# Quantized feed-forward rewritten: rounding in two passes on two engines, tiles turned one turn ahead, two output banks

**Trace summary.** The page is one execution under the profiler, slowest core; times in us unless marked ns, Lnnn a source line. Parts: engine busy times, 40 slices in busy tenths (PEclk is TensorE's granted clock), DMA queues, the critical chain, the costliest instruction groups (busy, mean ns, idle before and its releaser), DMA issues. The chain is left out here.

```text
span 5869.3 us, 116457 instructions
## 1 busy us (share of the span) xinstructions
PE 4829.5 (82%) x39915; PEld 3016.9 (51%) x39915; DVE 3892.1 (66%) x8221; ACT 2704.2 (46%) x3488; POOL 1917.0 (33%) x1366
## 2 busy tenths in 40 slices
PE   5985999999999965179985699999999999997432
PEld 4663555555555534156653366555656655554212
DVE  5766777777777846757654566666666666663468
ACT  3442555555555532135442255555555555554220
POOL 1220000000000013334441366656666666664000
PEclk9996999999999977589987699999999999998765
DMA  2112222121212102187730344434434444431000
GB/s 61 60 42 58 54 55 53 49 59 37 72 38 71 33 4 57 34 180 166 164 78 1 86 102 104 103 99 105 103 98 104 102 103 103 104 98 26 4 0 14
DMA packets 318122, 423.14 MB, mean 72 GB/s; under 512 B 95109, under 2 KB 196362, under 8 KB 315530
## 3 DMA queue, kind: packets, MB, share of 16 engines
q1 hardware_dynamic: 316298, 409.38, 28.5%
q10 hardware_dynamic: 1280, 6.56, 0.5%
HBM read 160.55 MB, written 97.80 MB: 44 GB/s over the span
## 5 line engine op out<-in xcount | busy, mean ns | idle before, releaser
L1807 DVE TENSOR_REDUCE c_maxima<-c_psA 128x1 f32<-128x512 f32 (+1 forms) x3328 | 2075.2, 664 | 719.3 <-PE c_psA L1581 670.6
L1446 ACT ACTIVATE YT<-c_psS 128x1024 f32<-128x1024 f32 (+1 forms) x1664 | 1634.2, 1022 | 1294.9 <-PE c_psS L1607 640.1
L1581 PE MATMUL c_psA<-c_KS,c_QS 96*128 96x512 f32 (+1 forms) x4096 | 1251.6, 393 | 117.3 <-DVE c_KP L1784 51.4
L1362 POOL TENSOR_TENSOR c_sums<-c_sums,YT 128x1024 f32<-128x1024 f32 x448 | 1064.2, 2375 | 93.6 <-POOL c_sums L1362 77.2
L1581 PEld LDWEIGHTS c_psA<-c_KS,c_QS 96*128 96x128 f32 x4096 | 662.6, 192 | 543.5 <-issue 260.8
L1624 PE MATMUL c_psO<-YT,XO 128*32 128x256 f32 (+1 forms) x9984 | 770.9, 389 | 2.2 <-ACT YT L1446 1.8
L1611 PE MATMUL c_psS<-c_QS,c_KS 98*128 98x256 f32 (+1 forms) x3328 | 506.2, 290 | 7.9 <-issue 6.8
L1607 PE MATMUL c_psS<-c_QS,c_KS 98*128 98x512 f32 (+1 forms) x1664 | 495.7, 410 | 6.9 <-issue 6.6
L1611 PEld LDWEIGHTS c_psS<-c_QS,c_KS 98*128 98x128 f32 (+1 forms) x3328 | 444.0, 186 | 85.2 <-issue 41.8
L1624 PEld LDWEIGHTS c_psO<-YT,XO 128*32 128x32 f32 (+1 forms) x9984 | 234.4, 108 | 352.0 <-issue 240.5
L879 DVE TENSOR_REDUCE a_neg_max<-a_psA 128x2 f32<-128x512 f32 (+1 forms) x448 | 283.6, 685 | 115.0 <-PE a_psA L677 114.0
(11 more groups left out here) (288 smaller groups left out, 5961.9 us busy)
## 6 DMA issues: line engine op xcount, KB each, us to landing
c_KS<-c_KP SPq DMA_DIRECT2D x1536, 64.0 KB, 2.0
c_KS<-c_KP SPq DMA_DIRECT2D x768, 72.1 KB, 2.1
c_KS<-c_k_parts SPq DMA_DIRECT2D x48, 800.5 KB, 11.1
c_k_parts<-c_KP SPq DMA_DIRECT2D x16, 1601.0 KB
a_KS<-a_k_parts SPq DMA_DIRECT2D x48, 512.0 KB
a_QS<-a_q_parts SPq DMA_DIRECT2D x48, 512.0 KB
c_QS<-c_q_parts SPq DMA_DIRECT2D x192, 128.0 KB
c_q_parts<-c_QP SPq DMA_DIRECT2D x80, 256.0 KB
```

The lines of the kernel that those rows point to most:

```text
L1362: nc.gpsimd.tensor_tensor(sums[:, :, :], before, E[:, (k * KT + q) % ER, :, :], ALU.add).then_inc(added, 1)
L1446: nc.scalar.activation(E[0:n, (k * KT + kt) % ER, :, :], psS[0:n, (k * KT + kt) % SR, :, :], ACT.Exp, scale=scale).then_inc(exped, 1)
L1581: ins = mm(psA[:, slot, j * n:j * n + n], QS[0:MAX_AT, slot_q, g if small else 0, hh, qt * P:qt * P + P], KS[0:MAX_AT, slot_k, g if small ...
L1807: nc.vector.tensor_reduce(maxima[:, qt, heads[0]:heads[0] + len(heads), c], src, AX.X, ALU.max).then_inc(free[job[0]], 1)
```

**Old kernel.**

| what | value |
|---|---|
| time, median of 3 runs | 5863.87 us (5858.19 to 5867.48) |
| the profiled execution | time 5870.98 us, span 5869.3 us |
| TensorE, VectorE, ScalarE, GpSimd busy | 82%, 66%, 46%, 33% of the span |
| last feed-forward | from 5481 us to the end, 388 us |
| its weights | 5481 to 5504 us |
| its layer norm | 5504 to 5544 us |
| turning and up projections | 5544 to 5657 us |
| gate, sigmoid | 5657 to 5757 us |
| product | 5757 to 5810 us |
| down projection, output | 5810 to 5869.3 us |

**Task.**

```python
BLOCK = 32; W_BITS = 4; ACT_BITS = 16

def act_qdq(x):
    qmax = 2.0 ** (ACT_BITS - 1) - 1.0
    scale = jnp.maximum(jnp.max(jnp.abs(x)) / qmax, 1e-12)
    return jnp.clip(jnp.round(x / scale), -qmax - 1.0, qmax) * scale

def fixed_qdq_u16(x):
    scale = 1.0 / 65536.0
    return jnp.clip(jnp.round(x / scale), 0.0, 65535.0) * scale

def lpbq_dequant(w):
    O, I = w.shape
    qmax = 2.0 ** (W_BITS - 1) - 1.0
    wb = w.reshape(O, I // BLOCK, BLOCK)
    s = jnp.maximum(jnp.max(jnp.abs(wb), axis=-1, keepdims=True) / qmax, 1e-12)
    wq = jnp.clip(jnp.round(wb / s), -qmax - 1.0, qmax) * s
    return wq.reshape(O, I)

def last_feed_forward(x):        # called on layernorm(x), its result added to x
    x = act_qdq(x)
    up = act_qdq(x @ lpbq_dequant(w_up).T)
    gate = act_qdq(x @ lpbq_dequant(w_gate).T)
    sig = fixed_qdq_u16(jax.nn.sigmoid(gate))
    gate = act_qdq(gate * sig)
    o = act_qdq(gate * up)
    return o @ lpbq_dequant(w_down).T
```

**Change tried.** Only `quantized_ffn` changes.

- A quantization takes two passes: scale and add the rounding constant, then subtract it and multiply by the scale. The clips to the 16-bit range are gone; the sigmoid keeps its upper clip.
- In the gate stage ScalarE does the first pass of the sigmoid's rounding and both passes of the up half (which stays an integer, its scale applied in the product); in the product and output stages it does the first pass. VectorE does the gate's two passes one chunk ahead.
- The weights' blocks are quantized with operands spread over the blocks, on all 1,152 columns or 384 at a time. They come after the layer norm, whose statistics run one turn ahead.
- TensorE turns the tiles of the next turn between the gate and the up projection. `xT` has two halves, and gate and up banks come free apart.
- The output stage uses two PSUM banks (of `psH`), stores have a semaphore for each half, and VectorE places a turn's operand before it adds the previous turn's result.
- Hardware loops are unrolled.

In the diff, longer runs of removed lines are left out; they stand in the kernel above.

```diff
         raw = sb("raw", [P, 3, QB * P])
-        wscale = sb("wscale", [P, 3, 2, QB * P // WBLOCK])
+        wscale = sb("wscale", [P, 3, 2, NBLOCKS])
         wT = sb("wT", [P, 3, QB * P])
-        z = sb("z", [P, TI, C])
-        xT = sb("xT", [C, TW])
+        xT = sb("xT", [C, 2, TW])
         UP = sb("UP", [P, QB, N])
         GT = sb("GT", [P, QB, N])
         sig = r.YT[:, 0:2 * CH].rearrange("p (a n) -> p a n", a=2)
@@ -2427,18 +2428,19 @@
             r.QT[:, 0:2 * QB * TW].rearrange("p (a f n) -> p a f n", a=2, f=QB)
         peaks = sb("peaks", [P, 5, max(NI, NC)])
         peak = sb("peak", [P, 5, 4])
+        rounds = sb("rounds", [P, 2])
         rows_out = sb("rows_out", [P, 2, TI, C])
-        norm = Norm(nc, ctx, f"{name}_norm")
+        norm = [Norm(nc, ctx, f"{name}_norm{half}") for half in range(2)]
         psT = ps("psT", [P, TW])
         psH = ps("psH", [P, 2 * QB, TW])
...
+        (loaded, vec, w_ready, w_turned, w_kept, own_max, all_max, scaled, z_ready, turned, xt_ready, hidden, h_kept,
+         gate_ready, sigmoided, up_rounded, multiplied, silu_rounded, o_rounded, o_placed, down, added) = (
              sem(n) for n in (
...
+                 "loaded", "vector_order", "weights_ready", "weights_turned", "weights_kept", "own_max", "all_max",
+                 "scaled", "z_ready", "turned", "xt_ready", "hidden", "hidden_kept", "gate_ready", "sigmoided",
+                 "up_rounded", "multiplied", "silu_rounded", "product_rounded", "product_placed", "down", "added"))
+        act_made = sem("scalar_order")
+        stored = [sem("stored0"), sem("stored1")]
         def chunk(buf, k):
             return buf[:, :, :].rearrange("p f n -> p (f n)")[:, k * CH:k * CH + CH]
@@ -2450,18 +2452,17 @@
                     sp.dma_start(raw[:, n, :].rearrange("p (t c) -> p t c", t=QB),
                                  w[nm].rearrange("(t p) c -> p t c", p=P)).then_inc(loaded, 16)
                 sp.dma_start(raw[:, DOWN, :], w["down"]).then_inc(loaded, 16)
...
+                for i in range(NI):
+                    sp.wait_ge(added, i + 1)
+                    sp.dma_start(out[i * TW:i * TW + TW, :].rearrange("(t p) c -> p t c", p=P),
+                                 rows_out[:, i % 2, :, :]).then_inc(stored[i % 2], 16)
+                for half in range(2):
+                    sp.wait_ge(stored[half], 16 * (NI // 2))
             @block.gpsimd
             def _(pool):
-                with pool.Fori(0, NI) as i:
-                    norm.root(pool, r, i)
+                for i in range(NI):
+                    norm[i % 2].root(pool, r, i // 2)
                 for n, q in enumerate((Q_X, Q_GATE, Q_UP, Q_SILU, Q_PRODUCT)):
                     pool.wait_ge(own_max, n + 1)
                     nc.gpsimd.partition_all_reduce(peak[:, q, 1:2], peak[:, q, 0:1], P, RMAX).then_inc(all_max, 1)
@@ -2470,156 +2471,209 @@
             def _(dve):
                 order = Order(dve, vec)
...
+                def find_peak(q, n):
                     nc.vector.tensor_reduce(peak[:, q, 0:1], peaks[:, q, 0:n], AX.X, ALU.max).then_inc(own_max, 1)
+                def find_scale(q):
                     dve.wait_ge(all_max, q + 1)
                     order.link(nc.vector.tensor_scalar(peak[:, q, 2:3], peak[:, q, 1:2], 1.0 / QMAX, TINY, ALU.mult, ALU.max))
-                    order.link(nc.vector.reciprocal(peak[:, q, 3:4], peak[:, q, 2:3]))
-
+                    nc.vector.reciprocal(peak[:, q, 3:4], peak[:, q, 2:3]).then_inc(scaled, 1)
+                    dve.wait_ge(scaled, q + 1)
+                def add_round(dst, src, q):
+                    return nc.vector.tensor_scalar(dst, src, peak[:, q, 3:4], ROUND, ALU.mult, ALU.add)
+                def scale_rounded(dst, q):
+                    return nc.vector.tensor_scalar(dst, dst, ROUND, peak[:, q, 2:3], ALU.subtract, ALU.mult)
+                def magnitude(q, k, src, axes):
+                    return nc.vector.tensor_reduce(peaks[:, q, k:k + 1], src, axes, ALU.max, apply_absolute_value=True)
+                def tiles(i):
+                    return slice(i * TI, i * TI + TI)
+                order.link(nc.vector.memset(rounds[:, 0:1], ROUND))
+                order.link(nc.vector.memset(rounds[:, 1:2], -ROUND))
+                norm[0].statistics(order, r, r.X[:, tiles(0), :])
+                for i in range(NI):
+                    if i + 1 < NI:
+                        norm[(i + 1) % 2].statistics(order, r, r.X[:, tiles(i + 1), :])
+                    order.link(norm[i % 2].apply(dve, i // 2, r.A[:, tiles(i), :], r.X[:, tiles(i), :]))
+                    ins = magnitude(Q_X, i, r.A[:, tiles(i), :], AX.XY)
+                order.link(ins)
+                find_peak(Q_X, NI)
                 dve.wait_ge(loaded, 48)
+                blocks = raw[:, :, :].rearrange("p n (k e) -> p n k e", e=WBLOCK)
+                scale, inverse = (wscale[:, :, a, :] for a in range(2))
+                flat = raw[:, :, :].rearrange("p n m -> p (n m)")
+                order.link(nc.vector.tensor_reduce(scale, blocks, AX.X, ALU.max, apply_absolute_value=True))
+                order.link(nc.vector.tensor_scalar(scale, scale, 1.0 / WMAX, TINY, ALU.mult, ALU.max))
+                order.link(nc.vector.reciprocal(inverse, scale))
                 for n in range(3):
...
+                    ins = nc.vector.tensor_tensor(blocks[:, n, :, :], blocks[:, n, :, :],
+                                                  inverse[:, n, :].unsqueeze(2).to_broadcast([P, NBLOCKS, WBLOCK]), ALU.mult)
+                order.link(ins)
+                order.link(nc.vector.tensor_scalar(flat, flat, ROUND, 1.0, ALU.add, ALU.mult))
+                order.link(nc.vector.tensor_scalar(flat, flat, ROUND, WMAX, ALU.subtract, ALU.min))
+                for n in range(3):
+                    nc.vector.scalar_tensor_tensor(blocks[:, n, :, :], blocks[:, n, :, :], -WMAX - 1.0,
+                                                   scale[:, n, :].unsqueeze(2).to_broadcast([P, NBLOCKS, WBLOCK]),
+                                                   ALU.max, ALU.mult).then_inc(w_ready, 1)
+                find_scale(Q_X)
+                for i in range(NI + 1):
+                    if i < NI:
+                        z = r.A[:, tiles(i), :]
+                        order.link(add_round(z, z, Q_X))
+                        scale_rounded(z, Q_X).then_inc(z_ready, 1)
+                    if i > 0:
+                        for n, dst, q in ((0, GT, Q_GATE), (1, UP, Q_UP)):
+                            dve.wait_ge(h_kept, ((i - 1) * 2 + n + 1) * QB)
+                            ins = magnitude(q, i - 1, dst[:, :, (i - 1) * TW:i * TW], AX.XY)
+                order.link(ins)
+                find_peak(Q_GATE, NI)
+                find_peak(Q_UP, NI)
+                find_scale(Q_GATE)
+                find_scale(Q_UP)
+                def gate_of(k):
+                    g = chunk(GT, k)
+                    order.link(add_round(g, g, Q_GATE))
+                    scale_rounded(g, Q_GATE).then_inc(gate_ready, 1)
+                gate_of(0)
                 for k in range(NC):
...
+                    g, sg = chunk(GT, k), sig[:, k % 2, :]
+                    if k + 1 < NC:
+                        gate_of(k + 1)
+                    dve.wait_ge(gate_ready, k + 1)
                     dve.wait_ge(sigmoided, k + 1)
...
+                    order.link(nc.vector.tensor_scalar(sg, sg, ROUND, 65535.0, ALU.subtract, ALU.min))
+                    nc.vector.scalar_tensor_tensor(g, sg, 1.0 / 65536.0, g, ALU.mult, ALU.mult).then_inc(multiplied, 1)
                     dve.wait_ge(multiplied, k + 1)
...
+                    ins = magnitude(Q_SILU, k, g, AX.X)
+                order.link(ins)
+                find_peak(Q_SILU, NC)
+                find_scale(Q_SILU)
+                dve.wait_ge(up_rounded, NC)
                 for k in range(NC):
                     g, u = chunk(GT, k), chunk(UP, k)
...
+                    dve.wait_ge(silu_rounded, k + 1)
+                    order.link(scale_rounded(g, Q_SILU))
+                    order.link(nc.vector.scalar_tensor_tensor(g, u, peak[:, Q_UP, 2:3], g, ALU.mult, ALU.mult))
+                    ins = magnitude(Q_PRODUCT, k, g, AX.X)
+                order.link(ins)
+                find_peak(Q_PRODUCT, NC)
+                find_scale(Q_PRODUCT)
+                for i in range(NI + 1):
+                    if i < NI:
+                        dve.wait_ge(o_rounded, i + 1)
+                        scale_rounded(oT[:, i % 2, :, :], Q_PRODUCT).then_inc(o_placed, 1)
+                    if i > 0:
+                        dve.wait_ge(down, i)
+                        if i > 2:
+                            dve.wait_ge(stored[(i - 1) % 2], 16 * ((i - 1) // 2))
+                        nc.vector.tensor_add(rows_out[:, (i - 1) % 2, :, :],
+                                             psH[:, (i - 1) % 2, :].rearrange("p (t c) -> p t c", c=C),
```

(133 more changed lines are left out.)

21 lines of the change are left out of this document (removed).

**After the run.** Faster: a run takes 2.7% less time than it did.

The changed kernel takes 5705.69 us (median of 4 runs, 5701.58 to 5709.75), the kernel before 5865.67 us (4 runs, 5858.19 to 5867.52). The ratio is 0.9729, 95% interval 0.9714 to 0.9745. The profiled execution has a span of 5699.7 us.

What follows compares the result with a forecast made beforehand. The prediction took the last feed-forward's 388 us as bound by a three-engine chain where TensorE works and by VectorE in the gate; terms -55, -41, -14, -25 and -23 gave -158, to 5706 us, range 5690 to 5728.

Steps and rivals of the forecast that it cites:

- one chain through three engines: Last feed-forward before, stages with TensorE: each turn chains VectorE, TensorE and ScalarE; TensorE busy 69 of 113 us.
- VectorE sets the stages without TensorE: Last feed-forward before, gate stage: VectorE was put as busy 97 of 100 us.
- Turns and up projections: Stage with tiles turned ahead: 6.3 us a turn plus 8 us for cold start and tail, 58 us for 113: -55.
- TensorE is the limit: Turns and up projections: VectorE's 36 and ScalarE's 30 us fit beside TensorE, at 6.3 us a turn.
- The clock rose as forecast: Turns and up projections: TensorE's clock, 0.73 before, should rise as the gaps go.
- Norm and weights: Start of the last feed-forward: norm about 32 us for 40, weights about 7 us for 23: -23.
- Gate: Gate stage: VectorE's 8.5 us a chunk, ScalarE's 8.3 just under; six chunks and start 55 to 57 us for 97: -41.
- The danger that ScalarE reloads its table at each change of function: Gate stage: two loads a chunk at 1.3 us would make ScalarE set the stage and give back 13 us.
- Product: Product stage: three scaling passes become one, 5.9 us a chunk after a 2 us ScalarE pass; 38 us for 53: -14.
- Output: Output stage: TensorE needs 5.0 us a turn cold, 2.9 us warm; about 34 us for 59: -25.
- The next operand hides behind it as forecast: Output stage: ScalarE's 1.5 and VectorE's 1.0 us for the next operand hide behind TensorE.

**Why the prediction was right, and where its terms were off.**

**The main cause.** Two things made most of the gain: an order of VectorE's work that lets the engines overlap where TensorE works, and fewer passes on VectorE where it works alone. In the last feed-forward VectorE was busy 259.0 of 388.9 us before and is busy 164.4 of 223.6 us after. So of the 165.2 us gained there, 94.6 us are work taken off VectorE and 70.7 us are time in which it no longer stands idle.

The largest single part is the order in the turns with TensorE: VectorE prepares the next group of tiles before it takes the maxima of the last one. With that order put back, and the tiles turned in their own turn, the stage took 110.2 us; with the tiles turned in their own turn alone 68.3 us; with neither put back 66.3 us. So 41.9 of the stage's 51.7 us hang on the order of two pieces of VectorE's work, measured with the tiles turned in their own turn; with the turning ahead kept it was not tried. Of the 41.9 us, 18.5 are TensorE's own busy time (69.3 to 50.8 us), at a granted clock of 0.75 and 0.95.

The gate and product stages became 56.3 us shorter together, and there the gain is passes: 29.9 us came from passes that are gone and 26.4 us from passes given to ScalarE. The theory that the experiments started from, mostly waiting that is gone, therefore holds for the norm and the turns, and not for the whole.

**What bounded the stages before.** The prediction said that where TensorE works a turn is one chain through three engines, and that VectorE sets the stages without TensorE. Right: with the old order put back the turn is that chain, 13.6 us, and with all rounding passes on VectorE the gate stage kept it busy for 72.3 of 75.0 us.

**Turns and up projections: the limit was the wrong one.** Forecast were 58 us, -55, with TensorE as the limit at 6.3 us a turn. Measured were 66.3 us, -51.7, at 7.60 us a turn. The step that failed is "TensorE is the limit": busy times that fit beside each other don't show that the waits do. VectorE, in order, placed group i+1 only after the maxima of turn i-1. These waited for the eviction of turn i-1, and TensorE wanted group i+1 turned before the up projection of turn i. That is a ring over five steps: up projection 2.59, eviction 1.58, maximum 1.75, two passes 0.9, turning 0.66 us, with the hand-overs 7.60 us. When the maxima were moved one more turn back the turn fell to 5.59 us, with TensorE busy without a gap, and the stage to 53.9 us.

The prediction named only the turning ahead as the source of this stage's gain. Taken away alone it cost 2 us, in the first and last turns: without it a turn is TensorE's products, ScalarE's eviction and its copy of the turned tiles one after the other, 7.58 us, and the turning ahead exchanged this ring for the one through VectorE of 7.60 us. The clock rose as forecast: the stage's granted clock went from 0.73 to 0.94. The 12 matmul records of a turn took 6.9 to 8.5 us before, and 5.15 us where the maxima were moved back and TensorE had no gap.

**Norm and weights: right in kind, under-sized.** Forecast -23, measured -30.5 us. (The prediction's own two terms, 40 to 32 and 23 to 7 us, make -24.) The norm was put at 32 us and took 24.7 us (38.9 before). With the statistics ahead VectorE is busy for 23.0 of these 24.7 us, about 3 us a turn; before, its step that applies the norm waited 12.9 us in all for GpSimd's root. VectorE's busy time of 22.6 of the 40 us said this already: the estimate left waits in that were to go. The weights took 6.7 us in wide passes after 15.3 us before, 11.0 of which went to 72 passes over 32 columns. Two waits are covered now as well: 4.9 us for the load of the weights by the norm, and 3.9 us for GpSimd's reduction after the norm by the weights. All this is read from the traces of before and after; no run took these changes back one by one.

**Gate.** Forecast 55 to 57 us, measured 54.2 us. The sum was right: three scaling passes, a product and a maximum a chunk on VectorE, ScalarE just beside it (busy for 49.9 and 48.1 us). The rows that the prediction gave for ScalarE's four passes held only the sigmoid; the rounding passes, put at up to 2.1 us, took 2.0 to 2.1. With all rounding passes on VectorE the stage took 75.0 us, so 22.0 us came from passes that are gone (97.0 to 75.0) and 20.7 us from ScalarE (75.0 to 54.2). The danger that ScalarE reloads its table at each change of function didn't come about. The trace has one load of 1.28 us in the whole feed-forward, while sigmoid and rounding passes alternate through six chunks. This is in line with the Trainium skill, "ScalarE: Activation LUTs", section "Table sets: the hidden batching unit": cheap functions such as identity and copy are part of every set.

**Product.** Forecast 38 us, measured 38.8 us; 7.9 us from passes that are gone, 5.7 us from ScalarE's first pass. The costs of one pass were taken over unchanged and nearly held: 1.28 us for a scaling pass, 2.35 us for this stage's product of 2,048 columns where 2.29 was used. A product or a maximum costs nearly twice a scaling pass, so what is left of a chunk is mostly these two. The Trainium skill, "VectorE: DVE Perf Modes", section "The perf-mode tier table (the rule you actually need)", says that in fp32 `tensor_scalar` runs at twice the rate and `tensor_tensor` at the single one. The trace of the kernel before nearly agrees: 1.23 to 1.29 us and 2.29 us for 2,048 columns.

**Output.** Forecast 34 us, measured 32.5 us. TensorE ran on at 2.9 us a turn after a first turn of 5.3 us, busy for 19.5 of the 20.0 us behind that first turn. The next operand hides behind it as forecast, but with nothing to spare: products 2.96, ScalarE's pass 1.68 (put at 1.5) and VectorE's 1.03 us follow one another on each half of the operand, and with hand-overs make 5.76 us for two turns. With one PSUM bank instead of two the stage took 39.0 us, with VectorE's sum put before the next operand 45.1 us, with ScalarE's pass back on VectorE 35.2 us. None alone comes near the 59.2 us of before; the order of sum and operand is the largest, 12.6 us. What they cost together was not run.

**The total.** That the predicted 5706 and the measured 5705.7 us agree so closely is luck. Two stages missed by +3.3 and -7.5 us, in opposite ways, the stages together gained 165.2 us where 158 were forecast, and the start of the feed-forward alone lay up to 12.8 us apart between traces. The range of 5690 to 5728 us was about as wide as that deserved.

What stays open is part of the 7.8 us of the turns' gain that neither order nor turning explains (118.0 to 110.2). The third pass over a group took 0.43 us in the trace before, 3.4 us in eight turns. TensorE was busy for 69.1 us in the stage of 118.0 us and for 69.3 us in that of 110.2 us, so the clock doesn't explain it. How the other 4.4 us divide between the unrolled loops and the rest wasn't tried.

**What to carry to other kernels.**

Before adding buffers, write down for each engine what it does between getting its input and giving the next, and add up the ring; an engine's total busy time says nothing about the rings. An engine that works in order should first do what others wait for, and put reductions that nobody waits for a full turn later still. Here preparing the next group before the maxima was worth 42 us, and taking the maxima one more turn later 12 us more. Look again after a pipelining change: here the stage was still bound by a ring that one more turn of lead opened. And a change that opens one ring can close another of the same length: turning the tiles ahead took away a ring of 7.58 us and left one of 7.60 us through VectorE, so by itself it showed almost nothing.

**What the runs showed of the hardware.**

Windows of the output stage after the change: its first turn, and the rest up to the last addition. The columns are stretch, length, busy PE, PEld, DVE, ACT, POOL, then PEclk, DMA share and GB/s.

```profile
5670.38:5675.64 5.26, 5.26 (x26) 5.26 (x27) 1.02 (x1) 0.29 (x1) 0.00 (x0) 0.54 0.02 3
5675.64:5695.60 19.96, 19.54 (x168) 18.78 (x167) 10.84 (x13) 10.00 (x6) 0.00 (x0) 1.00 0.32 93
```

- The same 24 matmul records of an output turn took 5.26 us in the first turn, after TensorE had been idle for 100.8 us, and 2.96 us two turns later. The granted clock was 0.54 in the first turn, near the lower of its two levels (1.2 GHz), and 1.00 behind it (2.4 GHz).
- The first six records of 512 columns in the up projections took 4.66 us in the trace after the change and 2.81 us where all rounding passes were on VectorE, with the same code ahead of them. The granted clock over them was 0.60 and 1.00. Those 1.9 us are the whole difference between stages of 66.3 and 64.4 us.
- ScalarE's 2.0 us passes and VectorE's 1.28 us passes ran side by side with no loss to VectorE: 1.286 us for its pass before, 1.282 us beside ScalarE.
- A pass of ScalarE over 2,048 columns whose scale is read for each partition took 2.08 us, one with a constant scale 2.00 us.
